# A pass of a recurrent and expert block with another order of its products, activations and weight fetches

## The diff under test

In a pass the projection for the decay (A) and its second product (B) move from steps 4 and 5 to steps 0 and 1, and the decay's exponentials stand behind the exponential of the group norm; the other projections and the mixes are put in order after them, and the two shared PSUM banks are dealt out anew. The squares of the rows before the second norm are made by four ScalarE activations in place of four VectorE reductions. The second feed-forward product stands at the end of its own pass. The gate and up weights of an expert and its down weights have semaphores of their own. The last expert's down product is made ahead of the last feed-forward, in two banks, and scaled and scattered block by block.

```diff
-        BANK = {"V": 0, "FO": 0, "R": 0, "B": 0, "H2": 0, "VAR": 1, "K": 1, "WO": 1, "A": 1, "G": 1, "C": 1}
+        BANK = {"V": 0, "VAR": 0, "K": 0, "WO": 0, "H2": 0, "FO": 1, "A": 1, "B": 1, "R": 1, "G": 1, "C": 1}
...
-                def load_expert(e):
+                def load_gu(e):
+                    if e >= 2:
+                        after(sp, gu_made, (e - 1) * NF)
+                    sp.dma_start(wx[:, e % 2, 0:2, :], d["ex_gu"][e:e + 1]
+                                 .rearrange("o p a f -> (o p) a f")).then_inc(gu_loaded[e % 2], 16)
+                def load_dn(e):
                     if e >= 2:
                         after(sp, y_made, e - 1)
...
+                    sp.dma_start(wx[:, e % 2, 2, :], d["ex_dn"][e:e + 1]
+                                 .rearrange("o p f -> (o p) f")).then_inc(dn_loaded[e % 2], 16)
...
                 def scatter(e, *blocks):
-                    after(pool, y_ready, e + 1)
+                    if e < E - 1:
+                        after(pool, y_ready, e + 1)
                     after(pool, dram_written, e * 16 * NB)
                     for q in blocks:
+                        if e == E - 1:
+                            pool.wait_ge(last_ready, q + 1)
...
                 def residual(c):
...
-                    for b in range(NB):
-                        V.tensor_tensor_reduce(h2[:, b, :], x2[:, b, :], x2[:, b, :], 1.0, 0.0, ALU.mult, ALU.add,
-                                               ms[:, 0, b:b + 1]).then_inc(ms_ready, 1)
-                    after(v, ms_ready, c * NB + NB)
-                    V.tensor_scalar(ms[:, 1, :], ms[:, 0, :], 1.0 / D, EPS_RMS, ALU.mult, ALU.add).then_inc(mse_ready, 1)
...
+                def squares_of_rows(c):
+                    after(act, taken["WO"], c + 1)
+                    for b in range(NB):
+                        A.activation(h2[:, b, :], x2[:, b, :], ACT.Square, accum_out=ms[:, 0, b:b + 1]
+                                     ).then_inc(ms_ready, 1)
+                    after(act, ms_ready, c * NB + NB)
+                    A.activation(ms[:, 1, :], ms[:, 0, :], ACT.Copy, scale=1.0 / D, bias=EPS_RMS).then_inc(mse_ready, 1)
...
+                def scale_last():
+                    e = E - 1
+                    after(v, dram_written, e * 16 * NB - 16 * NB)
+                    for b in range(NB):
+                        v.wait_ge(last_made, b // 2 + 1)
+                        half = pY if b < NB // 2 else pO
+                        V.tensor_scalar(y[:, e % 2, b, :], half[:, b * P:(b + 1) * P], xg[e % EP][:, b, e + D:e + D + 1],
+                                        None, ALU.mult).then_inc(last_ready, 1)
...
                         if i == 0:
                             sum_o(p - 1)
+                            if p >= 2:
+                                block_out(p - 2)
...
-                        if i == 2 and p >= 2:
-                            block_out(p - 2)
...
-                            mixes(p + 2, *{3: (MIX_R, MIX_K), 5: (MIX_W,), 6: (MIX_G,)}.get(i, ()))
+                            mixes(p + 2, *{2: (MIX_W,), 4: (MIX_K,), 5: (MIX_R,), 6: (MIX_G,)}.get(i, ()))
...
                         if i == 1:
+                            silu_step(e, f)
+                            if c < NSEG:
+                                tanh(c)
                             log_var(p - 1)
                             rstd(p - 1)
-                            if i == 4:
-                                tanh(c)
...
+                            if c < NSEG:
+                                decay(c)
...
+                        if i == 4:
+                            silu_step(e, f)
+                            squares_of_rows(p - 1)
+                            if c < NSEG:
+                                gate_next(c)
+                        if i == 5:
+                            silu_step(e, f)
                             rms(p - 1)
-                        if c < NSEG:
-                            if i == 5:
-                                decay(c)
-                                gate_next(c)
-                        if i == (5 if tail else 6):
+                        if i == 6:
                             h2_out(p - 1)
-                        if i == (6 if tail else 7):
-                            gelu(p - 1)
+                            silu_step(e, f)
+                            if not tail:
+                                x_out(e + 1)
+                                gelu(p - 1)
...
+                        if i == 0 and going:
+                            proj("A", MIX_W, c, (taken["C"], 2), (taken["FO"], p - 1))
                         if i == 1:
-                            if p >= 2:
-                                ff2(fin - 1, *([(taken["V"], c + 1)] if going else []))
-                            var(fin, (taken["C"], c) if p == 1 else (taken["F"], (p - 2) * NF + NF))
+                            var(fin, (taken["V"], c + 1) if going else (taken["F"], (p - 2) * NF + 3))
+                            if going:
+                                lora_out(c)
...
                         if i == 7:
-                            if tail:
-                                ff2(fin)
-                            else:
-                                add_o(p, 1)
-                expert_down(E - 1)
+                            add_o(p, 1)
+                            ff2(fin)
...
+                expert_down(E - 1)
+                ff1(last, 0, (taken["FO"], last))
+                ff1(last, 1)
+                ff2(last)
```

More of the change, by code:

```diff
@@ L300, in build @@
         pY_taken = sem("pY_taken")
-        w_loaded = [sem(f"w_loaded{i}") for i in range(2)]
+        gu_loaded = [sem(f"gu_loaded{i}") for i in range(2)]
+        dn_loaded = [sem(f"dn_loaded{i}") for i in range(2)]
+        last_made = sem("last_made")
+        last_ready = sem("last_ready")
         gathered = [sem(f"gathered{i}") for i in range(EP)]
@@ L387, in _ @@
                 sp.wait_ge(list_ready, 1)
-                load_expert(0)
-                load_expert(1)
+                for e in range(2):
+                    load_gu(e)
+                    load_dn(e)
                 sp.wait_ge(table_written, TABLE)
@@ L392, in _ @@
                     e0 = 2 * (p - 1)
+                    if p >= 2:
+                        load_gu(e0 + 1)
                     if p + 1 < NSEG:
@@ L395, in _ @@
                     if p >= 2:
-                        load_expert(e0 + 1)
-                    if p >= 2:
+                        load_dn(e0 + 1)
                         reload_x(p - 2)
                     if e0 + 2 < E:
-                        load_expert(e0 + 2)
+                        load_gu(e0 + 2)
+                        load_dn(e0 + 2)
                 reload_x(NSEG - 1)
@@ L867, in _ @@
                 place()
-                mixes(2, MIX_R, MIX_K)
+                mixes(2, MIX_W, MIX_K)
                 turn()
@@ L871, in _ @@
                     onehots(q)
-                mixes(2, MIX_W)
+                mixes(2, MIX_R)
                 list_out()
@@ L905, in _ @@
                             residual(p - 1)
-                        if i == 7 and c < NSEG:
+                        if i == 6 and c < NSEG:
                             own(c)
@@ L911, in _ @@
                             column(p, i)
-                        if i == 2 and p >= 2:
-                            block_out(p - 2)
-                        if c < NSEG and i == 3:
+                        if i == 4 and c < NSEG:
                             weigh_own(c)
                         if p + 2 < NSEG:
-                            mixes(p + 2, *{3: (MIX_R, MIX_K), 5: (MIX_W,), 6: (MIX_G,)}.get(i, ()))
+                            mixes(p + 2, *{2: (MIX_W,), 4: (MIX_K,), 5: (MIX_R,), 6: (MIX_G,)}.get(i, ()))
                 last = NSEG - 1
@@ L1119, in _ @@
                         e, f = n // NF, n % NF
[L1120 to L1123, removed]
                         if i == 0:
+                            if n:
+                                silu_step(e, f)
                             if c < NSEG:
@@ L1130, in _ @@
                         if i == 1:
+                            silu_step(e, f)
+                            if c < NSEG:
+                                tanh(c)
                             log_var(p - 1)
                             rstd(p - 1)
-                        if c < NSEG:
-                            if i == 2:
+                            if c < NSEG:
+                                decay(c)
+                        if i == 2:
+                            silu_step(e, f)
+                            x_out(e + 1)
+                            if c < NSEG:
                                 take_k(c)
+                        if i == 3:
+                            silu_step(e, f)
+                            if c < NSEG:
                                 take_r(c)
-                            if i == 4:
-                                tanh(c)
```

(122 more changed lines are left out.)

17 lines of the change are left out of this document (4 added, 13 removed).

## The program it belongs to

```python
h = rms_norm(x, ln1_w); xx = shift(h) - h
r, k, v = (h + xx*mu_r) @ Wr, (h + xx*mu_k) @ Wk, (h + xx*mu_v) @ Wv
g = silu((h + xx*mu_g) @ Wg)
w = w0 + tanh((h + xx*mu_w) @ wA) @ wB
decay = exp(-exp(w))
# per head, over time:  o = r @ (S + u*kv);  S = decay*S + kv
o = group_norm(o) * gn_w + gn_b
x = x + (o * g) @ Wo
s = x + gelu(rms_norm(x, ln2_w) @ ffn_w1) @ ffn_w2
# experts: scores = sigmoid(h @ gate_w.T); each expert takes its top 512 tokens
eo = (silu(xin @ gw + gb) * (xin @ up_w + up_b)) @ down_w + down_b
out = scatter_add(eo * score) + shared_expert
result = x_in + s * silu(out)
```

## Where the time went without the edit

| | before |
|---|---|
| time, median of 3 runs | 568.35 us (567.97 to 569.94) |
| the profiled execution's own time | 570.13 us |
| its span | 568.3 us |
| PE busy | 452.1 us (80%) |
| DVE busy | 414.1 us (73%) |
| ACT busy | 257.0 us (45%) |
| POOL busy | 344.2 us (61%) |
| chain that ended last, by engine | PE 58%, ACT 14%, DVE 12%, issue 6%, POOL 5%, DMA 3% |
| mean granted clock of TensorE | 0.926 |

### One profiled run, no edit

The page is one execution under the profiler, slowest core; times in us unless marked ns, Lnnn a source line. Parts: engine busy times, 40 slices in busy tenths (PEclk is TensorE's granted clock), DMA queues, the critical chain, the costliest instruction groups (busy, mean ns, idle before and its releaser), DMA issues.

```text
span 568.3 us, 6269 instructions
## 1 busy us (share of the span) xinstructions
PE 452.1 (80%) x2106; PEld 264.8 (47%) x2106; DVE 414.1 (73%) x751; ACT 257.0 (45%) x396; POOL 344.2 (61%) x253
## 2 busy tenths in 40 slices
PE   1878778777656789987988998898799899999900
PEld 1454345454542343743644555374365455566600
DVE  7586999988964597699589679869957946715206
ACT  3574352321112556437456564643745555445503
POOL 4960862450028788588588778868848866623440
PEclk9966999998896798998999999899899999999965
DMA  8206760000152821762392293166229214332239
GB/s 218 75 1 156 197 148 1 1 2 18 57 185 60 187 68 25 166 175 20 91 211 65 50 220 100 22 161 168 40 77 224 66 30 97 84 86 33 20 52 262
DMA packets 46785, 55.70 MB, mean 98 GB/s; under 512 B 4833, under 2 KB 39073, under 8 KB 45729
## 3 DMA queue, kind: packets, MB, share of 16 engines
q1 hardware_dynamic: 35488, 46.37, 30.7%
q0 software_dynamic: 11264, 8.92, 10.4%
HBM read 42.43 MB, written 12.85 MB: 97 GB/s over the span
## 4 chain that ended last, share of the span: by engine, by line
PE 58%; ACT 14%; DVE 12%; issue 6%; POOL 5%; DMA 3%; POOLq 0%; SPq 0%; DVEq 0%; ACTq 0%
PE pY L1348 9%; PE pG L1338 8%; PE pU L1339 7%; PE pR L1165 5%; PE pR L1233 4%; PE pO L1191 3%; PE pR L1225 2%; ACT second L1036 2%; PE pY L1255 2%; PE pR L1178 2%; PE pG L1244 2%; POOL second L440 2%; PE pU L1245 2%; ACT L1013 2%; PE pR L1206 2%
## 5 line engine op out<-in xcount | busy, mean ns | idle before, releaser
L449 POOL DMA_INDIRECT moe_sum<-y,idx x64 | 114.8, 1793 | 71.1 <-DVE y L750 56.3
L428 POOL TENSOR_TENSOR state<-state,k_sb 128x512 f32<-128x512 f32 x64 | 96.5, 1532 | 7.4 <-DVE state L579 3.3
L1036 ACT ACTIVATE second<-pG,ex_bias 128x512 f32<-128x512 f32 x64 | 44.0, 688 | 104.0 <-PE pU L1339 104.0
L562 DVE TENSOR_TENSOR_SCAN state<-dec,state 128x512 f32<-128x512 f32 x64 | 88.6, 1384 | 1.3 <-POOL state L428 1.2
L1338 PE MATMUL pG<-second 128*128 128x512 f32 x128 | 72.7, 652 | 10.9 <-issue 7.1
L743 DVE SCALAR_TENSOR_TENSOR second<-pU,ex_bias,second 128x512 f32<-128x512 f32 x64 | 47.0, 736 | 39.1 <-PE pY L1348 24.8
L571 DVE TENSOR_TENSOR rs<-r,state 128x512 f32<-128x512 f32 x64 | 69.3, 1082 | 0.2
L1339 PE MATMUL pU<-second 128*128 128x512 f32 x128 | 67.3, 608 | 0.0
L440 POOL DMA_INDIRECT second<-row_table,idx x32 | 37.3, 1165 | 45.0 <-DVE idx L734 36.1
L1348 PEld LDWEIGHTS pY<-second 128*128 128x128 f32 x512 | 59.6, 192 | 7.2 <-issue 6.7
L1348 PE MATMUL pY<-second 128*128 128x128 f32 x512 | 59.7, 275 | 0.0
(11 more groups left out here) (167 smaller groups left out, 784.4 us busy)
## 6 DMA issues: line engine op xcount, KB each, us to landing
state<-v_dram SPq DMA_DIRECT2D x8, 2048.0 KB, 12.5
second<-in_ex_gu SPq DMA_DIRECT2D x16, 512.0 KB, 3.4
second<-in_ex_dn SPq DMA_DIRECT2D x16, 256.0 KB, 3.7
row_table<-xa SPq DMA_DIRECT2D x8, 288.0 KB, 8.8
state<-in_x SPq DMA_DIRECT2D x4, 512.0 KB, 5.8
v_dram<-v_sb SPq DMA_DIRECT2D x8, 256.0 KB
moe_sum<-y SPq DMA_DIRECT2D x8, 256.0 KB, 2.3
xa<-in_x SPq DMA_DIRECT2D x8, 256.0 KB, 14.3
```

The lines of the kernel that those rows point to most:

```text
L428: G.tensor_tensor(kvS[:, i, 1:SEG + 1], vb[:, VPOS[i], :], k_sb, ALU.mult).then_inc(kv_ready, 1)
L449: G.indirect_dma_start(moe_sum[:, :], bass.IndirectOffsetOnAxis(ap=idx[:, e * NB + q:e * NB + q + 1], axis=0), y[:, e % 2, q, :], None, co ...
L562: V.tensor_tensor_scan(kvS[:, i, 1:SEG + 1], dec[c % 2], kvS[:, i, 1:SEG + 1], kvS[:, i, 0:1], ALU.mult, ALU.add).then_inc(scan_done, 1)
L1036: A.activation(sg[:, f % 2, :], pG[f % 2][:, :], ACT.Silu, bias=ex_bias[:, 0, e * NF + f:e * NF + f + 1]).then_inc(sg_ready, 1)
```

## Measured

Change in run time: +1.6%.

The changed kernel takes 578.13 us (median of 4 runs, 577.05 to 578.87) and the kernel before, timed beside it, 569.14 us: 1.0157 times as long, 95% interval 1.0118 to 1.0196. The change makes the kernel slower by about 9 us.

What follows compares the result with a forecast made beforehand. The prediction took six like passes to be bound by TensorE, the busiest engine, waiting for ScalarE and VectorE. Its sum was 568 - 27 (passes) - 4 (tail) = 537 us; it forecast 538 us, range 521 to 556.

Steps and rivals of the forecast that it cites:

- The failed step: In each of six passes, ScalarE's 6.5 us for the decay's exponentials and table loads: 4.5 us gained, 27 us in all.
- Weights fetched per product: Expert weight fetches in the passes: counted as nothing, since no wait of TensorE for weights shows.
- Row squares off VectorE: Four row squares a pass, 944 ns each, leave VectorE for ScalarE, which has room: 3.8 us off VectorE.
- The tail: Kernel's end: GpSimd waits 7.5 us for the last expert; its down product put ahead and scaled in quarters gains 4 us.
- Both table loads of the decay: In each pass on ScalarE, the load for the decay's exponentials and the one back to Silu, 1.28 us each, go.
- The counter case: VectorE's feed-forward wait and longer exponentials before the third Silu outweigh 6.5 us; passes grow 2 us, 580 us; slower 0.08.

## Looking back

### Why the prediction was wrong

The forecast was 538 us, faster; measured were 578.13 us, slower than 569.14 us by a ratio of 1.0157. Below, a pass is counted from one centring product of the group norm on TensorE to the next; the middle passes are the second to the fifth of eight.

**The main cause of the outcome** is that the new order gives TensorE more waits than it takes away: from the second pass to the sixth they rise from 23.3 to 35.1 us, in pass 7 from 1.5 to 6.3. Two orders make the new waits: one on VectorE, and the places of TensorE's products behind ScalarE's work. Moving a few lines of each took the loss away and more (569.45, 566.09 and 551.67 us, below).

**The order on VectorE** is one that the prediction did not look at. The change puts a mix of 0.75 us (for the next projections) in front of a scan, in each of the four middle passes. The scan then runs beside two of GpSimd's k*v products and takes 3.88 us in place of 1.28. In the fourth pass the sum of the own product (of r, u, k and v of the same token) starts 13.1 us after the weighing of its rows, against 11.5 with the mix behind the scan, and the first feed-forward product waits 1.65 us for it. Behind this wait and one of 2.69 us for the Gelu, TensorE's clock falls: a mean of 0.72 of full speed was granted over the 6 us from 365 us on, part of them at the lower of its two levels, against 1.00 from 340 to 350 us. The kernel before shows such a fall in three of its four middle passes as well (a mean of 0.96 over each, against 0.97 in the changed kernel), so the clock is not what sets the two apart. With the mix alone put behind the scan, three of these passes fell from 51.4 to some 48.1 us (the fourth to 49.8) and the kernel to 569.45 us, level with the kernel before (ratio 0.9986, interval 0.9945 to 1.0028). With both mixes put behind the own product it took 566.09 us (0.9933, 0.9899 to 0.9968). With the second feed-forward product put back into the next pass (VectorE's sum of it and the decay's first projection moved along) the kernel took 565.23 us; GpSimd's products missed the weighing there too, so what the product's new place costs by itself stays open.

**The failed step: 4.5 us of a 6.5 us stretch in each pass, 27 us in all.** The prediction took the stretch in which the chain of waits ran through ScalarE (the decay's exponentials between two table loads) for a time in which TensorE had nothing to do. The windows of the trace before show TensorE busy for 4.22 of those 6.47 us; it was working off other products, and its real wait was 2.25 us. So no more than 2.25 us a pass, and 13.5 us in six, could come from there directly. That wait is gone, as forecast; new waits of TensorE for ScalarE ate what it gave. With VectorE's lateness removed (both mixes behind the own product), a middle pass of the changed order still has waits of 0.4 us (decay), 1.24 (the K projection's bank), 1.08 (the rows) and 2.69 (the first Gelu, 0.97 before), 5.4 us together, and takes 47.1 to 48.8 us, no less than the 46.9 to 48.6 of before.

**Pass 7 shows that cost alone**, since neither k*v products nor mixes run in it. It went from 36.89 to 41.82 us. Its waits on TensorE were 0.51 (the group norm) and 0.97 us (the Gelu) before; after, they are 1.66 (the group norm), 1.94 (the rows) and 2.69 (the Gelu): 4.8 us more, which is nearly the whole loss. The change put the transposed rows directly behind the step whose Silu ScalarE takes first, and the expert's inputs between the halves of the first feed-forward product, where their copy delays the Gelu's table load. With these two put one place later and earlier, and the mixes behind the own product, the waits for rows and Gelu fell to 0.23 and 1.08 us, pass 7 to 39.10 us and the kernel to 551.67 us, 0.9691 of the kernel before (0.9632 to 0.9749). The wait for the group norm kept its 1.65 us; no run isolated it. So the gain that was forecast was there to be had for a good part, but not in the order that the change gave the products.

**Weights fetched per product, counted as nothing because no wait of TensorE for weights shows: a misreading.** In the kernel before, TensorE's gate product waits 1.0 to 1.8 us for the second expert's weights in each pass from the second to the sixth, 7.1 us in all; the profile names that wait "issue", but each of the five ends within 0.11 us of the landing of the expert's fetches, 13 to 14 us after their issue. In the changed kernel, where the gate and up weights are fetched sooner and have a semaphore of their own, no such wait is left. So this part gave something that the sum left out, and the loss elsewhere was larger by it. No run put it back alone.

**Row squares off VectorE, 3.8 us a pass: not there.** The prediction took four squares at their mean of 944 ns. That mean was mostly the wait of the first of four squares beside GpSimd's products (3.39 us; the others 0.28). With those products cut to one column the squares took 288 ns each. What the squares had waited, the weighing of the own term and a scan waited instead, and VectorE's busy time stayed (413.3 against 414.1 us). On ScalarE the squares cost TensorE no wait that a trace showed.

**The tail, 4 us: right.** The stretch from pass 8's centring product to the end fell from 66.28 to 58.07 us. With the feed-forward's product put back into the next pass, so that this stretch holds the same products as before, it took 61.60 us, 4.7 less than before. In five kernels with the changed kernel's end the stretch took 57.9 to 60.4 us, so the figure is good to some 2 us.

**Both table loads of the decay go: right for the loads.** In three middle passes ScalarE loads tables 15 times, against 21 before. It did not shorten the pass, for the reasons above.

**The counter case, 580 us** if each pass grew by 2 us, had half the reason, and its nearness to 578.13 us is in part luck: four passes grew by 2.8 to 4.5 us and one by 4.9, two shrank, and the gain at the end stands in its sum at nothing. The longer run of exponentials did delay the third Silu and TensorE's output product (1.25 us). VectorE's wait for the feed-forward at the start of a pass, 1.25 us before, is 3.0 us, but no run isolated it; with the product put back into the next pass that wait was still 2.2 us.

### What to carry to other kernels

A stretch of the chain of waits on another engine is not idle time of the engine that you want to speed up: read how busy that engine was in the same stretch before counting it. A wait that the profile puts down to "issue" can be one for a transfer: compare its end with the landings. When VectorE and GpSimd work on the same memory, the mean of an instruction can be another's duration; compare its shortest and longest case before you count on removing it, and ask which instruction will stand in its place. When products are moved closer to what they need, look at the order on the engine in between: a product that stands one step too near waits for everything that this engine takes first.

### What the runs showed of the hardware that was not expected

A VectorE instruction with two inputs in SBUF was held through a whole run of GpSimd products, not through one: the weighing of the own term, 0.75 us alone, started 0.09 us after the first of three products and took 4.20 us, past the end of the third (3.72 us for the three). The scan took 3.88 us though its record starts 0.32 us ahead of GpSimd's pair. The Trainium skill, page "SBUF — State Buffer", section "Who interferes with whom", says that the two engines share a pair of ports and that the one that issues second is blocked until the first finishes. The trace agrees that VectorE is blocked and not slowed in proportion: the weighing ends 0.6 us after the third product and the scan 1.1 us after the second of its pair, which is near the 0.75 and 1.28 us that they take alone. That it stays blocked over three instructions, and that the one with the earlier record lost, is more than the page says (a record's start need not be the moment at which the ports are taken; no run here tells). It is not so in each place: in the kernel with the feed-forward's product put back, VectorE instructions were held by 0.83 and 0.90 us beside three such products, and these took 4.75 us in place of 3.72.

Which instruction is held turns on small shifts, as of a mix of 0.75 us: the same eight products a segment cost the kernel before about 1 us in all and the changed kernel about 14 us (one run each with the products cut).
